# A graph layer and a routed expert layer: the edge walk in beats, sort and projection side by side, smaller gather ring

## What was changed

`edge_tables`, `sort_edges` and `project` become one block, `prepare`. The projection's work moves from VectorE to ScalarE and GpSimd, the biases go through a matmul, and TensorE does 20 node tiles before the sort's first transposition and then two between any two of them. In the walk, the order within each engine is set in beats: each operation works on a step so many beats ahead or behind. TensorE makes both transpositions of the scan together. It loads its group register at the end of a beat. The maxima need 9 small matmuls instead of 12, the offsets go from VectorE to ScalarE, and so do the loads of queries and resets (from SyncE). GpSimd gathers by group, 391 times 4, into a ring of 8 groups. The ring of the expert stage goes from 32 groups to 8, and its slot is asked for one group later.

```diff
-RING = 32
+RING = 8
+OHR = 9; PS = 4; KVR = 8; LEAD = 2; RLEAD = 0
...
+        BETWEEN = (20, 2, 2, 2, 2, 2, 2, 2, 2, 2, 2, 2, 2, 2, 3)
...
+        def order(tile, flip):
+            w = 0
+            for f, n in enumerate(BETWEEN):
+                for _ in range(n):
+                    tile(w)
+                    w += 1
+                flip(f)
...
             def _(pool):
-                def gather(s, first):
-                    if not first:
-                        pool.wait_ge(ok["msg"], s.v - (LOOP - 1))
-                    pool.wait_ge(ok["idx"], s.v + 1)
...
+                for n in range(NG):
+                    if n >= 4:
+                        pool.wait_ge(kv_landed[n % 4], 16 * G * (n // 4))
+                        pool.sem_inc(ok["ring_seen"], 1)
+                    if n >= KVR:
+                        pool.wait_ge(ok["used"], n - KVR + 1)
+                    for t in range(n * G, (n + 1) * G):
+                        pool.indirect_dma_start(out=KV[:, t % (KVR * G), :], ...)
...
             def _(v):
-                    scan(s + 1)
-                    v.wait_ge(ok["max"], s.v + 1)
-                    v.tensor_reduce(tile_max[:, :], ...)
-                    scale_sums(s + (-1), w_last)
...
+                    tile_maxima(s)
+                    difference(s + (-1))
+                    segment_max(s + 1)
+                    scan(s + 2)
+                    raise_max(s)
+                    add_sums(s + (-2))
+                    window(s + 1)
+                    message(s + (-1))
+                    fall(s)
+                    product(s + 4)
+                    scale_sums(s + (-1))
+                    logits(s + 4)
+                    keep_max(s)
+                    group(s + 5)
...
             def _(act):
+                    weights(s + (-1))
+                    act.wait_ge(ok["m_fall"], s.v + 1)
+                    act.activation(fac[ring(s, 2)][:, :], m_fall[ring(s, 2)][:, :], ACT.Exp, scale=SCALE)
+                    wide(s + (-1))
+                    one_hot(s + 7)
+                    turn_copy(s + 6)
+                    fetch(s + 7)
+                    offsets(s + 8)
...
             def _(pe):
-                    pe.wait_ge(ok["m_new"], s.v + 1)
-                    for t in range(G):
-                        pe.matmul(ref_ps[:, t * HEADS:(t + 1) * HEADS], ohT[s.slot][:, t, :], m_new[:, :], start=True, stop=True)
-                    pe.transpose(runT_ps, running[:, :], k.ident[0:TG, 0:TG]).then_inc(ok["small"], 1)
-                    sums(s + (-1))
-                    g = load(pe, k.g_tab, s + 1, NT - G)
-                    turn_logits(s + 2)
-                    maxima(s + 1, g)
-                    turn(s + AHEAD)
-                    queries(s + 3)
+                    turn_logits(s + 3)
+                    references(s)
+                    maxima(s + 1)
+                    queries(s + 5)
+                    sums(s + (-1))
+                    turn(s + 7)
+                    group(s + 2)
...
 def route_experts(nc, k):
...
                 for n in range(RNG):
+                    if RING <= n + RLEAD < RNG:
+                        old = n + RLEAD - RING
+                        end = sp.value_load(k.rlast_tab[0:1, old:old + 1], min_val=1, max_val=RSTEPS)
+                        sp.wait_ge(ok["val"], end)
+                        sp.sem_inc(ok["used"], 1)
                     sp.wait_ge(gathered[n % 4], 16 * RG * (n // 4 + 1))
                     sp.sem_inc(ok["tiles"], RG)
-                    if RING <= n + 1 < RNG:
-                        end = sp.value_load(k.rlast_tab[0:1, n + 1 - RING:n + 2 - RING], min_val=1, max_val=RSTEPS)
-                        sp.wait_ge(ok["val"], end)
-                        sp.sem_inc(ok["used"], 1)
```

More of the change, by code:

```diff
@@ L13 @@
+import itertools
 from contextlib import ExitStack
@@ L42 @@
 PASS = 6 * LOOP
-AHEAD = 4
-LOADS = RUN + LOOP - 1
+OHR = 9
+PS = 4
+KVR = 8
+LEAD = 2
+RLEAD = 0
 NS = RUN + 2 * LOOP - 1
@@ L91, in bc, with prepare @@
     return ap.broadcast_to(shape)
-def edge_tables(nc, k, src, dst):
+def prepare(nc, k, x, wts, biases, src, dst, edge_index):
     with ExitStack() as ctx:
         sb = lambda n, s, d: ctx.enter_context(nc.sbuf_tensor(n, s, d))
[L98 to L210, removed]
@@ L213, in sort_edges @@
-def sort_edges(nc, k, edge_index):
-    with ExitStack() as ctx:
-        sb = lambda n, s, d: ctx.enter_context(nc.sbuf_tensor(n, s, d))
-        ends = sb("so_ends", [P, 2, RT], I32)
+        ps = lambda n, s, d: ctx.enter_context(nc.psum_tensor(n, s, d))
+        x_sb = k.acc[:, :, 0:D]
+        ones = sb("pp_ones", [P, P], F32)
+        threshold = sb("pp_threshold", [P, 1], F32)
+        part = sb("pp_part", [P, 1], F32)
+        steps = sb("pp_steps", [P, NS], F32)
+        eps = sb("pp_eps", [P, 1], F32)
@@ new lines, in prepare @@
+        r_passed = sb("so_passed", [P, RNS], F32)
+        r_wstep = sb("so_wstep", [P, RNS], F32)
+        r_gstep = sb("so_gstep", [P, RNS], F32)
+        r_lasts = sb("so_lasts", [1, RNG], F32)
+        stats = sb("pr_stats", [P, NW, 6], F32)
+        mean_var = sb("pr_mean_var", [P, NW, 2], F32)
+        rstd = sb("pr_rstd", [P, NW], F32)
+        shift = sb("pr_shift", [P, NW], F32)
+        w_sb = sb("pr_w", [P, 2, 4 * D], F32)
+        b_row = sb("pr_b", [1, 4 * D], F32)
+        b_part = [sb(f"pr_b_part{i}", [1, 4 * D], BF16) for i in range(3)]
@@ new lines, in prepare @@
+        b_parts = sb("pr_b_parts", [3, 4 * D], BF16)
+        ones3 = sb("pr_ones3", [3, P], BF16)
+        xs = [sb(f"pr_xs{i}", [P, 2 * D], F32) for i in range(LOOP)]
+        kv = [sb(f"pr_kv{i}", [P, 2 * D], F32) for i in range(PS)]
+        q3 = [sb(f"pr_q3_{i}", [P, 3 * D], BF16) for i in range(PS)]
+        xt = [sb(f"pr_xt{i}", [P, 2, P], F32) for i in range(2)]
+        qf = [sb(f"pr_qf{i}", [P, D], F32) for i in range(2)]
+        resid = [sb(f"pr_resid{i}", [P, D], F32) for i in range(2)]
@@ new lines, in prepare @@
+        xt_ps = ps("pr_xt_ps", [P, 2, P], F32)
+        kv_ps = [ps(f"pr_kv_ps{i}", [P, 512], F32) for i in range(2)]
+        qs_ps = [ps(f"pr_qs_ps{i}", [P, 512], F32) for i in range(2)]
+        flip_ps = [ps(f"so_flip{h}", [P, 4, P], F32) for h in range(2)]
+        tab_ps = ps("pp_tab", [P, 512], F32)
+        names = ("made", "padded", "edges", "casts", "rows", "differs", "turned_rows", "evacuated_rows", "table", "tab_products", "kept",
+                 "ends_in", "sort", "flipped", "copied",
+                 "w_in", "b_in", "b_rounded", "b_rest", "b_ready", "stats", "norm", "sqrt",
+                 "xn", "turned", "xt", "products", "kv", "skip", "qf", "hi", "resid", "mid", "lo")
@@ L246, in sort_edges @@
+        ROWS_AT = 9
+        full = E // P - P * (KROW - 1)
+        rest = E % P
+        e0 = P * P * (KROW - 1)
+        ready = []
+        table_at = {}
+        def order(tile, flip):
[5 more added lines that the diff above has]
+                flip(f)
+            assert w == NW
         with nc.Block() as block:
@@ L259, in _, with moments @@
             @block.vector
             def _(v):
-                d = Count(dve)
-                wait = lambda: v.wait_ge(dve, d.n)
+                def moments(g):
+                    a, b = X_PARTS[g]
+                    v.wait_ge(x_in[g], 32 if g == 2 else 16)
+                    for w in range(a, b):
+                        t = v.bn_stats(stats[:, w, :], x_sb[:, w, :])
+                    t.then_inc(ok["stats"], 1)
+                    v.wait_ge(ok["stats"], 2 * g + 1)
+                    for w in range(a, b):
+                        t = v.bn_aggr(mean_var[:, w, :], stats[:, w, :])
+                    t.then_inc(ok["stats"], 1)
@@ L263, in _ @@
+                scales(0)
+                moments(1)
+                moments(2)
+                d = Count(ok["sort"])
+                wait = lambda: v.wait_ge(ok["sort"], d.n)
                 held = {"at": 0, "flips": 0}
@@ new lines, in rows, with tile @@
+                def rows(b):
+                    if b == 0:
+                        pe.wait_ge(ok["rows"], 2)
+                    else:
+                        pe.wait_ge(ok["evacuated_rows"], b)
+                    for j, row in enumerate((srcf_row, dstf_row, last_row)):
+                        t = pe.transpose(tab_ps[:, j * P:(j + 1) * P], row[:, b, :], k.ident[:, :])
+                    t.then_inc(ok["turned_rows"], 1)
+                def tile(w):
+                    if w + 1 < NW:
+                        turn(w + 1)
+                    p = w % 2
+                    pe.wait_ge(ok["xt"], w + 1)
+                    if w >= 2:
+                        pe.wait_ge(ok["kv"], w - 1)
+                        pe.wait_ge(ok["skip"], w - 1)
+                        pe.wait_ge(ok["hi"], w - 1)
+                    if w == 0:
+                        pe.wait_ge(ok["b_ready"], 48)
+                    for bank, at in ((kv_ps[p], 0), (qs_ps[p], 2 * D)):
```

(198 more changed lines are left out.)

669 lines of the change are left out of this document (340 added, 329 removed).

## What the kernel has to compute

```python
def _gnn_layer(x, edge_index, ...):
    q, k, v = (x @ Wq + bq), (x @ Wk + bk), (x @ Wv + bv)         # (n, 8, 32)
    logits = einsum('ehd,ehd->eh', q[dst], k[src]) / sqrt(32)
    expv = exp(logits - segment_max(logits, dst)[dst])
    attn = expv / segment_sum(expv, dst)[dst]
    agg = segment_sum(attn[:, :, None] * v[src], dst)
    y = x + gelu(agg + (x @ Wskip + bskip))
    return layernorm(y) * gamma + beta

def _forward(x, W_gat, ..., edge_index):                          # experts
    h = x @ W_gat                                                 # (n, 4, 4)
    e = leaky_relu(a_src[src] + a_dst[dst], 0.2)                  # loops added to the edges
    alpha = softmax of e over the edges of each dst
    scores = layernorm(segment_sum(h[src] * alpha)).mean over heads
    w = softmax of the top 2 of 4 scores
    return sum over experts of g[..., None] * (gelu(x @ W1 + b1) @ W2 + b2)

x = x + _gnn_layer(_layernorm(x), stack([src, dst]), ...)
x = x + _forward(_layernorm(x), ...)
```

## Baseline

| | |
|---|---|
| median of 3 runs | 6453.37 us |
| the profiled execution: time, span | 6473.92 us, 6472.1 us |
| busy: TensorE (PE), VectorE (DVE) | 3831.9 us, 3858.9 us |
| busy: ScalarE (ACT), GpSimd (POOL) | 2270.7 us, 2764.6 us |
| mean granted TensorE clock | 0.78 |
| gathers of the walk, of the expert stage | 1776, 1024 |
| HBM read, written | 637.67 MB, 87.58 MB |

### Its profile

The page is one execution under the profiler, slowest core; times in us unless marked ns, Lnnn a source line. Parts: engine busy times, 40 slices in busy tenths (PEclk is TensorE's granted clock), DMA queues, the critical chain, the costliest instruction groups (busy, mean ns, idle before and its releaser), DMA issues. The chain is left out here.

```text
span 6472.1 us, 105090 instructions
## 1 busy us (share of the span) xinstructions
PE 3831.9 (59%) x26410; PEld 2749.9 (42%) x26411; DVE 3858.9 (60%) x11116; ACT 2270.7 (35%) x5357; POOL 2764.6 (43%) x2821
## 2 busy tenths in 40 slices
PE   1176666666666666666666666642213777777770
PEld 0133455554554555454545455432101444444450
DVE  7776666665666666566666666667201555555567
ACT  0002444443444444344444444431001444444440
POOL 0002444444444444444444444430575666666500
PEclk5587787887788778778878778875555999999895
DMA  1155554544455454454545445552111111111106
GB/s 59 36 195 172 151 152 147 153 150 146 149 157 154 148 153 149 147 151 144 156 142 150 149 149 153 154 180 99 13 8 11 25 28 25 28 28 25 25 25 238
DMA packets 383892, 732.28 MB, mean 113 GB/s; under 512 B 72786, under 2 KB 243162, under 8 KB 383322
## 3 DMA queue, kind: packets, MB, share of 16 engines
q0 software_dynamic: 174848, 476.23, 26.6%
q1 hardware_dynamic: 182490, 223.57, 10.4%
q10 hardware_dynamic: 25984, 25.69, 1.3%
HBM read 637.67 MB, written 87.58 MB: 112 GB/s over the span
## 5 line engine op out<-in xcount | busy, mean ns | idle before, releaser
L653 POOL DMA_INDIRECT KV<-kv_d,idx x1776 | 1763.5, 993 | 2498.3 <-DVE msg L758 1385.1
L1218 POOL DMA_INDIRECT re_src<-src_tab_d,rsrc x1024 | 997.4, 974 | 560.1 <-issue 294.2
L856 PE MATMUL agg_ps<-msg,oh 128*128 128x264 f32 x3512 | 1147.2, 481 | 0.0
L692 DVE TENSOR_TENSOR prod<-KV,Q 128x1024 f32<-128x1024 f32 x441 | 536.8, 1217 | 611.2 <-remote 456.4
L856 PEld LDWEIGHTS agg_ps<-msg,oh 128*128 128x128 f32 x3512 | 785.9, 236 | 167.1
L833 PE MATMUL Q<-q,ohT 128*128 128x256 bf16 x5304 | 807.6, 313 | 3.8 <-issue 3.6
L801 ACT COPY ohT<-ohT_ps 128x512 bf16<-128x512 bf16 x443 | 259.6, 586 | 1424.3 <-remote 947.4
L833 PEld LDWEIGHTS Q<-q,ohT 128*128 128x128 bf16 x5304 | 581.6, 113 | 118.0 <-issue 3.6
L790 ACT ACTIVATE square<-iota_b,off 128x128 bf16<-128x128 bf16 x1772 | 559.5, 387 | 20.3 <-issue 16.0
L863 PE MATMUL small_ps<-m_new,ohT 128*128 128x8 bf16 x1756 | 115.0, 171 | 755.7 <-DVE m_new L738 666.6
L758 DVE TENSOR_TENSOR msg<-KV,msg 128x1024 f32<-128x1024 f32 x439 | 533.6, 1216 | 14.0 <-ACT msg L808 12.1
(11 more groups left out here) (253 smaller groups left out, 6470.8 us busy)
## 6 DMA issues: line engine op xcount, KB each, us to landing
q<-q_d SPq DMA_DIRECT2D x444, 192.0 KB
KV<-kv_d,idx POOLq DMA_INDIRECT x1776
y_d<-ex_y ACTq DMA_DIRECT2D x56, 448.0 KB
rg_ye<-y_d SPq DMA_DIRECT2D x7, 3584.0 KB, 11.7
nu_xs<-xs_d SPq DMA_DIRECT2D x7, 2688.0 KB, 11.9
re_src<-src_tab_d,rsrc POOLq DMA_INDIRECT x1024
kv_d<-kv SPq DMA_DIRECT2D x49, 256.0 KB, 2.0
xs_d<-xs SPq DMA_DIRECT2D x49, 256.0 KB, 2.2
```

What stands on the lines that cost most here:

```text
L653: pool.indirect_dma_start(out=KV[s.slot][:, t, :], out_offset=None, in_=k.kv_d, in_offset=bass.IndirectOffsetOnAxis(ap=idx[s.slot][:, t:t ...
L692: v.tensor_tensor(prod[:, :, :], KV[s.slot][:, :, 0:D], Q[s.offset % 2][:, :, :], ALU.mult).then_inc(ok["prod"], 1)
L856: m = pe.matmul(agg_ps[:, 0:HEADS * HW], oh32[s.offset % 2][:, t, :], msg[s.offset % 2][:, t, :, :].rearrange("p h e -> p (h e)"), start=( ...
L1218: pool.indirect_dma_start(out=gs[:, t % (RING * RG), :], out_offset=None, in_=k.src_tab_d, in_offset=bass.IndirectOffsetOnAxis(ap=k.rsrc[: ...
```

## A guess before measuring

The prediction took the walk, at 8.56 us a step, to be bound by rounds between TensorE and VectorE, neither engine being the limit by its own work. 6453 - 950 - 180 - 60 = about 5260 us, range 4900 to 5700.

## Measured

Change in run time: -14.3%.

The changed kernel takes 5511.05 us (median of 10 runs, 5501.85 to 5515.3), the kernel before 6454.27 us (median of 10 runs): about 943 us less. The ratio is 0.8567, with a 95% interval of 0.8536 to 0.8597. Ratios are taken over the faster runs of each kernel, so one can differ a little from the ratio of the medians beside it.

The account below looks back on a forecast made before the run.

Parts of the forecast that it names:

- Its largest term, the walk: Walk over the edges: beats give TensorE-VectorE waits slack, 6.3 us a beat, 446 beats make 2810 us, 950 us less.
- the two others: Preparation, 180 us less with projection beside the sort, and expert stage, 60 us less with a ring of 8 groups.
- a part of the long waits would stay: Walk: part of VectorE's waits before tile maxima and product, some 925 us in all, stays, their cause unnamed in the trace.
- Its case for a slower end: Walk and experts: ScalarE paces 9 us a beat, small ring holds experts back 100 us, about 6630 us; slower 0.04.
- Preparation: Before the walk: projection put beside the sort, the sort remains, about 380 us up to the walk instead of 560, 180 less.
- Expert stage: Expert stage: ring of 8 groups lets work begin after some 85 us instead of 340, but only 60 us less counted.
- The mis-sized term: Expert stage behind its head: 768 gathers must still be issued in the last 1400 us, so only 60 us less.

## Afterwards

### Why the prediction was right in its direction and range, though the gain came out smaller

The forecast was 5260 us, with 4900 to 5700, and the time is 5511 us. Its largest term, the walk, was 380 us too large, and the two others together were 154 us too small; that they made up for a part of it is chance.

**The main cause.** In the old kernel GpSimd issued the walk's gathers as soon as it could, often eight in a row for some 10 us. In such a run the signals by which TensorE tells VectorE and ScalarE that it is done reached them up to 7 us late, about once in four steps. VectorE's two largest waits, before the tile maxima and before the product, came to 499 and 426 us. With half the gathers left out, the old walk took 2329 us instead of 3723, 5.30 us a step; with all the gathers but half the bytes it took 3708. So half of the gathers cost the old walk some 1390 us, and half of the bytes next to nothing. A pause of 1.83 us behind every four gathers, with none left out, brought the wait before the maxima from 467 us down to 126, though GpSimd then needed 8.09 us a step and the kernel gained only 1.6%. The changed walk gathers for 391 groups instead of 444, and its beat of 6.85 us leaves GpSimd a pause of 2.15 us behind each. The long waits are gone, and the walk takes 3153 us: 570 of the 967 us that the two traces differ by. When the same gathers were released two groups at a time, a wait of 382 us came back before the maxima and the kernel took 5799.6 us, 289 more than with the change.

The rule by which buffers are given back is not what spaces the gathers: the old walk, too, freed one group with every message. In its trace 118 of 410 groups of gathers follow the group before without a pause, and the messages that released them are 5.4 us apart (median), hardly more than the 4.9 us that four gathers take; the other 292 were released by messages 10.5 us apart. The even beat is what keeps them apart now.

**The walk: the mechanism misread, the term too large.** The prediction held that the step is a round between TensorE and VectorE, and that beats would cure it by slack: 6.3 us a beat, 950 us less. It was 570. The rounds cost nothing that matters: with few gathers the old order ran with VectorE busy for 97% of the time. It also said that a part of the long waits would stay, as their cause wasn't known. None of the long ones stayed; the cause should have been looked for, since two waits of four to five microseconds on results that TensorE had long delivered were the largest rows of the stage.

**What bounds the beat instead.** The prediction took the busier engine plus a little. What sets the beat is a loop through ScalarE: message, fall, one-hots, two loads, offsets, weights, message, 6.85 us. Its case for a slower end named this engine, at 9 us. Moving the loads and offsets behind the weights broke the loop, 188 of 430 beats became shorter than 6 us, and the kernel didn't get faster (5508.63 us in its fastest run, median 5604.88): GpSimd's pauses shrank and the late signals came back, 359 us before the maxima. So the loop is not a loss to be had back; it happens to give GpSimd its pauses.

**Preparation: right.** The sort was to remain and the projection to vanish beside it, 180 us less; it was 226. Up to the walk VectorE's work fell from 419 to 300 us, as the projection's went to ScalarE and GpSimd, and its idle time from 166 to 59. The sort itself got no quicker: its large comparisons take 0.79 us on the mean where they took 0.69, which is a part of why VectorE is busy for 91% of a stretch of the sort where it was 82%.

**Expert stage: right in kind, too small.** The head in which GpSimd issued 256 gathers at a stretch and the others crawled was to shrink from 340 to 85 us, but the gathers were thought to need most of the time anyway: 60 us less. It was 168, and the old kernel with the small ring alone took 6267.29 us, about 200 less, 180 of them in this stage. The mis-sized term is the time behind the head: 1400 us for 768 gathers, 1.82 us each, had been taken as a bound. But in the old stage the last of them went out at 6125 us, 1.6 us each, and the stage ran on for another 212 us without a gather; with the small ring alone 948 gathers took 1490 us, 1.57 each.

The Trainium skill's page "Perfetto Trace Analysis", section "DMA Instruction — SWDGE (GPSIMD)", says that the profiler's end of a DMA that GpSimd issues is the end of descriptor generation, not of the movement of data. This case agrees: a gather of the walk shows 995 ns with rows of half the bytes and 992 ns with whole rows.

**Left open.** Why a run of gathers holds up other engines' signals isn't shown by any row; only that it does, and that their number and spacing decide. Nor is it shown whether only TensorE's signals came late or its results too, as the profile records when a semaphore rose but models when a matmul ended. With the gathers released in pairs the changed walk took 3443 us, still 280 less than the old one, so some 290 of the 570 us hang on the spacing. The rest, from 53 groups fewer, the order in beats, and the work that left VectorE (101 us, chiefly the offsets), wasn't tried apart. An estimate from the numbers above: 1390 us for 888 gathers is 1.57 us each, so 212 fewer would be some 330 us, more than the 280 that are left; the parts don't simply add up. The register load of TensorE, which the change moves, was not tried alone.

### What to carry to other kernels

When two engines wait for a third that has long finished, look at what a fourth is doing in that time: here GpSimd's gathers, issued without a pause, made TensorE's signals late, and with half of them left out the old order ran at VectorE's own speed. Give a ring of gathers only the depth that its consumer needs, and release slots one at a time; a deeper ring lets the issuing engine run on just when the others start (8 groups instead of 32 took about 200 us off the old kernel). Before shortening a loop, ask which pause it provides: here what 188 shorter beats of 430 gained was paid back in full by the others.

### What the runs showed of the hardware that wasn't expected

A signal can come late without its sender or its receiver being busy: transposes that ended at 1086.37 us released their copy at 1093.71. TensorE also did little in the expert stage's old head, where 256 gathers went out: a window of the kernel before behind its start shows 106 matmuls in 277 us.

```profile
4623.00:4900.00 277.00, 40.51 (x106) 17.54 (x107) 12.04 (x53) 11.29 (x14) 211.56 (x213) 0.50 0.11 8
```

The DMA engines were busy for 11% there, so it isn't for want of bandwidth. After the change the expert stage still issues its gathers in runs of eight (9.8 us) with pauses of 2.4 us, and 72 of 169 copies of transposes on ScalarE start more than 3 us after their transposes end. In the row of these copies 442 us of idle time end with "remote", at no instruction that had just finished:

```profile
L1474 ACT COPY re_ohT<-re_ohT_ps 128x1024 bf16<-128x1024 bf16 x179 | 180.6, 1009 | 519.6 <-remote 442.3
```

Whether that costs the stage time wasn't tried, and how long a run must be to hold up signals stays open.

TensorE's granted clock was higher where the long waits were gone: 0.80 of full speed on the mean of the old walk, 0.97 in the new one and 0.99 with half the gathers. After one long wait, in which TensorE was busy for 0.87 of 6.8 us, the next 6.3 us were granted 0.52, about the lower level of 1.2 GHz, and the eight matmuls of a step's sums then took 3.89 us where they take 2.05 at full clock.
